# Attention block with routed two-layer FFN: V as the stationary operand of the values' products, sums of the probabilities and the norms' factors on GpSimd

## The edit

In `values` the two heads of a key tile are now done together: V (128 keys x 64) is the stationary operand, the slot of probabilities (512 columns) moves, head 0 into partitions 0 to 63 and head 1 into partitions 64 to 127 of the bank of the query half. The result is already turned. POOL adds up the probabilities of the key tiles, both heads at once, in `psum`; the step `oT` multiplies a block of ones by those sums, which gives the denominator in every partition of a head, and DVE takes the reciprocal and multiplies. POOL also makes the factors of the four norms (variance to 1/sqrt, three Newton steps). The bank of `dgather_a` and `dgather_b` that DVE emptied is emptied by ACT. `STEADY` has another order.

```diff
-ONE_FILL = {"xnT": "AD", ... "oT": "AD", ... "dgather_a": "AD", "dgather_b": "AD"}
+ONE_FILL = {"xnT": "AD", ... "oT": "DD", ... "dgather_a": "AA", "dgather_b": "AA"}
...
@@ ScalarE, scores
                             act.wait_ge(S["pv_filled"], n + 1 - RING)
+                            act.wait_ge(S["probs_summed"], sums((n - RING) // HEADS))
...
-                elif step == "oT" and i == 0:
-                    act.wait_ge(S["ring_filled"], CLOSED[step, b, i])
-                    copy(oT[:, 0:BANK], ring_bank(step, b, i)).then_inc(S["ring_by_A"], 1)
@@ VectorE
-                elif step in NORM_SLOT and i == 1:
-                    factors(step)
...
-                elif step == "values" and i % (HEADS * T) >= HEADS * (T - 1):
-                    ...
-                    chain.then(V.reciprocal(rden[:, 4 * qh:4 * qh + 4, h:h + 1], o[:, :, DH:VW]))
-                    V.tensor_tensor(heads[:, 4 * qh:4 * qh + 4, h, :], o[:, :, 0:DH], rden[...].broadcast_to([P, 4, DH]),
-                                    ALU.mult).then_inc(S["heads_ready"], 1)
-                elif step == "oT" and i == 1:
-                    V.tensor_copy(oT[:, BANK:N], filled(step, b, i)).then_inc(S["ring_by_D"], 1)
+                elif step == "oT":
+                    sums_spread = filled(step, b, i)
+                    dve.wait_ge(S["pv_filled"], KEYS * b + HEADS * T * (i + 1))
+                    half = oT[:, BANK * i:BANK * i + BANK]
+                    chain.then(V.reciprocal(half, sums_spread))
+                    V.tensor_tensor(half, half, banks[2 + i][:, :], ALU.mult).then_inc(S["ring_by_D"], 1)
@@ GpSimd
+            for step, b, i in PROGRAM:
+                if step == "values" and i % 2 == 1:
+                    ...
+                    pool.wait_ge(S["probs_ready"], KEYS * b + i + 1)
+                    now = pT[:, (i - 1) % RING:(i - 1) % RING + 2, :]
+                    ...
+                    R.tensor_tensor(psum[qh][:, :, :], had, now, ALU.add).then_inc(S["probs_summed"], 1)
+                elif step in NORM_SLOT and i == 1:
+                    ...
+                    pool.wait_ge(S[step + "_stats"], b + 1)
+                    chain.then(R.tensor_scalar(pv[:, :], mv[:, slot, :, 1], a, c, ALU.mult, ALU.add))
+                    chain.then(R.tensor_scalar(ps[:, :].bitcast(I32), pv[:, :].bitcast(I32), -0.5, float(0x5F3759DF), ALU.mult, ALU.add))
+                    for k in range(3):
+                        chain.then(R.tensor_tensor(pt[:, :], ps[:, :], ps[:, :], ALU.mult))
+                        chain.then(R.tensor_tensor(pt[:, :], pt[:, :], pv[:, :], ALU.mult))
+                        chain.then(R.tensor_scalar(pt[:, :], pt[:, :], -0.5, 1.5, ALU.mult, ALU.add))
+                        chain.then(R.tensor_tensor(rstd if k == 2 else ps[:, :], pt[:, :], ps[:, :], ALU.mult))
+                    chain.then(R.tensor_tensor(pt[:, :], mean, rstd, ALU.mult))
+                    R.tensor_scalar(factor[:, slot, 1, :], pt[:, :], -1.0, None, ALU.mult).then_inc(S[step + "_ready"], 1)
@@ TensorE
                 elif step == "values":
...
-                    for q in range(4):
-                        for j in range(2):
-                            last = M(banks[2 + h][G * j:G * j + G, VW * q:VW * q + VW], pT[:, i % RING, P * q + G * j:P * q + G * j + G],
-                                     vv[b % 2][:, kt, h, :], start=(kt == 0 and q == 0), stop=(kt == T - 1 and q == 3))
-                    last.then_inc(S["pv_filled"], 1)
+                    for h in range(HEADS):
+                        M(banks[2 + qh][DH * h:DH * h + DH, :], vv[b % 2][:, kt, h, :], pT[:, (i - 1 + h) % RING, :], start=(kt == 0), stop=(kt == T - 1))\
+                            .then_inc(S["pv_filled"], 1)
                 elif step == "oT":
...
-                    for t in range(4):
-                        last = nc.tensor.transpose(bank[:, P * t:P * t + P], heads[:, 4 * i + t, :, :].rearrange("p h d -> p (h d)"), ident)
+                    for h in range(HEADS):
+                        last = M(bank[DH * h:DH * h + DH, :], ones[:, :], psum[i][:, h, :], start=True, stop=True)
```

More of the change, by code:

```diff
@@ L19 @@
 HEADS, DH = 2, 64
-VW = DH + 1
 T = N // P
@@ L58 @@
 for _word in """
[L59 to L71, removed]
@@ L72 @@
-norm_y.3/1 scores.2/2 dstage2.2 norm_y.4/1 norm2.0/1 values.2/2
+norm2.0 norm1.0/2 dstage2.3/-1 values.3/1 scores.4/1 dstage2.4/-1 values.4/1 dstage2.5/-1 norm2.1 values.5/1 norm2.2 norm2.3
+scores.5/1 values.6/1 dstage2.6/-1 dstage2.7/-1 values.7/1 xt.0 xt.1 scores.6/1 xq.0 values.8/1 norm1.1/2 end.0/-1 logits.0
+top2.0 xq.1 scores.7/1 end.1/-1 values.9/1 route.0 values.10/1 norm1.2/2 prob.0 values.11/1 gather_a.0 gather_b.0 values.12/1
+gather_b.1 norm1.3/2 gather_b.2 scores.8/1 values.13/1 values.14/1 spread.0 gather_b.3 gather_b.4 values.15/1 gather_b.5 xnT.0/2
@@ new lines @@
+gather_b.6 values.16/1 scores.9/1 end.2/-1 gather_b.7 gather_a.1 values.17/1 gather_a.2 stage1.0 qkv.0/2 gather_a.3 values.18/1
+gather_a.4 scores.10/1 stage1.1 gather_a.5 qkv.1/2 gather_a.6 values.19/1 gather_a.7 stage1.2 scores.11/1 end.3/-1 xnT.1/2
+qkv.2/2 stage2.0 values.20/1 qkv.3/2 values.21/1 gelu.0 stage2.1 stage2.2 gelu.1 turn.0 qkv.4/2 scores.12/1 stage1.3 values.22/1
+qkv.5/2 values.23/1 gelu.2 values.24/1 turn.1 stage2.3 gelu.3 scores.13/1 turn.2 turn.3 values.25/1 oT.0/1 qkv.6/2 dlogits.0
@@ new lines @@
+dlogits.1 dlogits.2 dlogits.3 scores.14/1 values.26/1 qkv.7/2 end.4/-1 dlogits.4 dlogits.5 dlogits.6 dlogits.7 scores.15/1
+values.27/1 values.28/1 top2.1 route.1 kT.0/2 values.29/1 dgather_a.0 values.30/1 dgather_a.1 prob.1 dgather_a.2 dgather_a.3
+values.31/1 dgather_a.4 rms.0/2 dgather_a.5 dgather_b.0 oT.1/1 dgather_a.6 spread.1 wo.0/1 qT.0/2 qT.1/2 dgather_b.1 dgather_b.2
+wo.1/1 kT.1/2 dgather_b.3 norm_y.0/1 dgather_a.7 dgather_b.4 dgather_b.5 scores.0/2 dstage1.0 norm_y.1/1 dstage1.1 dgather_b.6
@@ L73 @@
+dgather_b.7 scores.1/2 dstage1.2 norm_y.2/1 norm_y.3/1 dstage1.3 values.0/2 scores.2/2 dstage2.0 dstage2.1 values.1/2 values.2/2
+scores.3/2 dstage2.2 norm_y.4/1
 """.split():
@@ L122, in emptied_by @@
     return [(step, i, ONE_FILL[step][i % 2])] if step in ONE_FILL else []
-ONE_FILL = {"xnT": "AD", "qkv": "AA", "kT": "AD", "qT": "AD", "oT": "AD", "wo": "DD", "xt": "AA", "logits": "DD", "route": "DD", "spread": "DD",
-            "gather_b": "DD", "gather_a": "DD", "dgather_a": "AD", "dgather_b": "AD"}
+ONE_FILL = {"xnT": "AD", "qkv": "AA", "kT": "AD", "qT": "AD", "oT": "DD", "wo": "DD", "xt": "AA", "logits": "DD", "route": "DD", "spread": "DD",
+            "gather_b": "DD", "gather_a": "DD", "dgather_a": "AA", "dgather_b": "AA"}
 IN_PAIRS = {"stage1", "stage2", "dstage1"}
@@ L179, in build_program @@
         k_scale = [sb(f"k_scale{i}", [P, T, HEADS]) for i in range(2)]
-        vv = [sb(f"vv{i}", [P, T, HEADS, VW]) for i in range(2)]
+        vv = [sb(f"vv{i}", [P, T, HEADS, DH]) for i in range(2)]
         kT = sb("kT", [P, N])
@@ L184, in build_program @@
         y = sb("y", [P, T, C])
-        heads = y[:, :, :].rearrange("p t (h d) -> p t h d", h=HEADS)
-        oT = xnT
+        psum = [sb(f"psum{i}", [P, HEADS, BANK]) for i in range(QH)]
+        ones = sb("ones", [P, DH])
+        oT = sb("oT", [P, N])
         x2 = [sb(f"x2{i}", [P, T, C]) for i in range(2)]
@@ L220, in build_program @@
         rv = sb("rv", [P, 4 * T])
-        rden = sb("rden", [P, T, HEADS])
+        ps, pt, pv = sb("ps", [P, T]), sb("pt", [P, T]), sb("pv", [P, T])
         ms, bits = sb("ms", [P, 4]), sb("bits", [P, 2], I32)
@@ L234, in build_program @@
         names = ["norm1_ready", "norm1_applied", "norm_y_ready", "norm_y_applied", "norm2_ready", "norm2_applied", "end_ready", "end_applied",
-                 "qkv_ready", "squares_ready", "squares_summed", "q_scaled", "scores_filled", "probs_ready", "pv_filled", "heads_ready", "x2_ready", "xq_ready",
+                 "qkv_ready", "squares_ready", "squares_summed", "q_scaled", "scores_filled", "probs_ready", "pv_filled", "probs_summed", "x2_ready", "xq_ready",
                  "ring_filled", "ring_by_A", "ring_by_D", "gap_ready", "gap_exp", "hot_ready",
-                 "spread_ready", "gelu_ready", "hid_turned", "out_ready", "out_stored", "dve_chain"]
+                 "spread_ready", "gelu_ready", "hid_turned", "out_ready", "out_stored", "dve_chain", "pool_chain",
+                 "norm1_stats", "norm_y_stats", "norm2_stats", "end_stats"]
         S = {n: sem(n) for n in names}
@@ L248, in v_tile, with sums @@
         def v_tile(b, t):
-            return vv[b % 2][:, t, :, 0:DH]
+            return vv[b % 2][:, t, :, :]
+        def sums(j):
+            return (T - 1) * (j // T) + max(j % T, 1)
         def ring_bank(stage, b, i):
@@ L384, in set_up @@
                 dve.wait_ge(s_attw, 112)
-                for i in range(2):
-                    setup(V.memset(vv[i][:, :, :, DH:VW], 1.0))
+                setup(V.memset(ones[:, :], 1.0))
```

(67 more changed lines are left out.)

## The program it belongs to

```python
xn = _layernorm(x, ln_g, ln_b)                       # of a layernormed x
q, k, v = (split_heads(xn @ W.T) for W in (Wq, Wk, Wv))   # 2 heads of 64
q = _rmsnorm(q, q_gamma) * SCALE
k = _rmsnorm(k, k_gamma)
sim = jnp.einsum('bhid,bhjd->bhij', q, k)
attn = jax.nn.softmax(sim, axis=-1)
out = jnp.einsum('bhij,bhjd->bhid', attn, v)
out = out.transpose(0, 2, 1, 3).reshape(b, n, DIM) @ Wo.T + bo
...
x = x + _layernorm(out)
x = x + _layernorm(ffn(_layernorm(x)))   # ffn: per token of 1024 values (128 tokens a batch), top 2 of 64 experts,
                                         # Y = A[idx] @ xs @ B[idx].T, up (32x32 to 64x64), gelu, down (64x64 to 32x32)
```

## The kernel as it stood

| | before |
|---|---|
| time, median of 3 runs | 871.77 us (870.33 to 876.13) |
| profiled execution: time, span | 875.47 us, 873.7 us |
| mean granted clock of PE | 0.921 |
| PE busy | 728.8 us (83% of the span) |
| PE weight loads busy | 523.3 us (60%) |
| DVE busy | 680.3 us (78%) |
| ACT busy | 459.7 us (53%) |
| POOL busy | 0.2 us (0%) |
| chain that ended last | PE 65%, DVE 19%, issue 9%, ACT 5% |

### One profiled run, no edit

The page is one execution under the profiler, slowest core; times in us unless marked ns, Lnnn a source line. Parts: engine busy times, 40 slices in busy tenths (PEclk is TensorE's granted clock), DMA queues, the critical chain, the costliest instruction groups (busy, mean ns, idle before and its releaser), DMA issues.

```text
span 873.7 us, 45473 instructions
## 1 busy us (share of the span) xinstructions
PE 728.8 (83%) x20896; PEld 523.3 (60%) x20896; DVE 680.3 (78%) x1921; ACT 459.7 (53%) x905; POOL 0.2 (0%) x4
## 2 busy tenths in 40 slices
PE   3689899989899998989998889989998969767561
PEld 2356466866577665756676656856675547644550
DVE  3886778779789797789888877879887766887643
ACT  4366575647375664566564745576565516320411
POOL 0000000000000000000000000000000000000000
PEclk9699899999999999999999999999999989856775
DMA  9500000000000100010001000010000000000000
GB/s 229 183 2 2 25 2 5 4 28 4 4 4 4 52 3 4 4 53 3 5 4 52 3 3 5 4 52 3 5 4 29 2 4 5 28 2 4 3 28 25
DMA packets 4862, 19.22 MB, mean 22 GB/s; under 512 B 1088, under 2 KB 1600, under 8 KB 4032
## 3 DMA queue, kind: packets, MB, share of 16 engines
q1 hardware_dynamic: 4672, 16.32, 6.1%
HBM read 12.13 MB, written 4.19 MB: 19 GB/s over the span
## 4 chain that ended last, share of the span: by engine, by line
PE 65%; DVE 19%; issue 9%; ACT 5%; DMA 0%; DVEq 0%; ACTq 0%
PE bank L640 14%; PE bank L649 13%; PE ring L721 6%; PE ring L778 5%; PE ring L620 4%; PE ring L602 3%; PE ring L735 3%; PE ring L747 3%; PE ring L761 3%; PE ring L606 3%; DVE bn L421 2%; DVE tok L572 2%; ACT pT L329 2%; DVE gb L556 2%; DVE tok L563 1%
## 5 line engine op out<-in xcount | busy, mean ns | idle before, releaser
L329 ACT ACTIVATE pT<-bank,shift,k_scale 128x512 f32<-128x512 f32 x256 | 185.4, 775 | 214.2 <-PE bank L640 213.9
L640 PE MATMUL bank<-qT,kT 64*128 64x512 f32 x512 | 167.0, 674 | 9.3 <-ACT pT L329 8.5
L649 PEld LDWEIGHTS bank<-vv,pT 128*64 128x64 f32 x4096 | 133.8, 140 | 46.3 <-issue 36.9
L649 PE MATMUL bank<-vv,pT 128*64 128x65 f32 x4096 | 150.5, 227 | 9.5 <-issue 7.3
L778 PEld LDWEIGHTS ring<-ga,tok 64*32 64x32 f32 x4096 | 47.3, 121 | 62.5 <-issue 61.8
L778 PE MATMUL ring<-ga,tok 64*32 64x32 f32 x4096 | 54.5, 209 | 34.1 <-issue 27.9
L721 PEld LDWEIGHTS ring<-gb,xq 32*32 32x32 f32 x4096 | 51.0, 143 | 40.7 <-DVE ga L556 16.3
L721 PE MATMUL ring<-gb,xq 32*32 32x64 f32 x4096 | 56.9, 245 | 18.8 <-issue 12.3
L640 PEld LDWEIGHTS bank<-qT,kT 64*128 64x128 f32 x512 | 48.2, 192 | 40.7 <-ACT pT L329 24.4
L556 DVE STREAM_TRANSPOSE ga<-ring 128x512 f32<-128x512 f32 x64 | 64.7, 1075 | 3.6 <-PE ring L606 3.6
L556 DVE STREAM_TRANSPOSE gb<-ring 128x512 f32<-128x512 f32 x64 | 59.7, 1044 | 0.3
(11 more groups left out here) (121 smaller groups left out, 1081.7 us busy)
## 6 DMA issues: line engine op xcount, KB each, us to landing
xin<-in_x SPq DMA_DIRECT2D x8, 512.0 KB, 3.4
out<-ydn SPq DMA_DIRECT2D x8, 512.0 KB, 3.0
wdn<-in_w_down SPq DMA_DIRECT2D x1, 2048.0 KB, 22.9
gb<-in_a_up SPq DMA_DIRECT2D x2, 512.0 KB, 8.7
gb<-in_b_up SPq DMA_DIRECT2D x2, 512.0 KB, 12.2
ga<-in_a_down SPq DMA_DIRECT2D x2, 512.0 KB, 15.3
ga<-in_b_down SPq DMA_DIRECT2D x2, 512.0 KB, 18.7
bdn<-in_bias_down SPq DMA_DIRECT2D x1, 512.0 KB, 23.4
```

The costliest lines, as they stand in the source:

```text
L329: A.activation(pT[:, n % RING, :], banks[h][:, :], ACT.Exp, bias=shift[:, 0:1], scale=k_scale[b % 2][:, i % T, h:h + 1]).then_inc(S["probs ...
L640: M(banks[h][:, :], kT[DH * h:DH * h + DH, kt * P:(kt + 1) * P], qT[DH * h:DH * h + DH, qh * BANK:(qh + 1) * BANK], start=True, stop=True) ...
L649: last = M(banks[2 + h][G * j:G * j + G, VW * q:VW * q + VW], pT[:, i % RING, P * q + G * j:P * q + G * j + G], vv[b % 2][:, kt, h, :], st ...
```

## Forecast, written ahead of the run

PE was taken to set the pace, busy for 728.8 of 873.7 us. From 872 us, +5 for PE's work and -25 for DVE's relief (21) and the new order (4) gave 852 us, range 828 to 882 us with 8 chances in 10.

## On the chip

The kernel now needs 5.9% more time.

| | before | after |
|---|---|---|
| time, median | 872.06 us (4 runs) | 922.15 us (4 runs, 916.06 to 925.5) |
| ratio | | 1.0591 (95% interval 1.0549 to 1.0633) |
| profiled execution: time, span | 875.47, 873.7 us | 919.70, 917.9 us |
| PE, DVE, ACT busy | 728.8, 680.3, 459.7 us | 738.8, 666.5, 507.8 us |
| POOL busy | 0.2 us | 382.3 us |

The kernel is 50 us slower. The three lines on PE's idle time are sums over PE's entries in the list of waits. The span of the profiled execution grew by 44.2 us. PE is busy for only 10 us more; it waits 60 us longer for DVE and 6 us longer for ACT, and its issue gaps are 35 us shorter (that the number of matmuls, 17312 records for 20896, is why these shrank is argued, not shown).

What follows compares the result with a forecast made beforehand.

Steps and rivals of the forecast that it cites:

- a reciprocal runs at the pace of a copy, 0.7 us: On DVE, 16 reciprocals and 16 products of 512 columns were put at some 0.7 us each, 22 us together.
- The danger on POOL: Slow POOL sums and norm steps deliver `pT` slots and factors late, giving about 890 us; slower by over 1% had 0.19.
- The relief of DVE: Norm steps, copies, old divisions and turned copies leave DVE; net of reciprocals and products, it loses about 110 of 680 us.
- The worth of that relief: By DVE's 19% of the chain that ended last, about 110 us less DVE work saves about 21 us.
- PE's own work: Values' and ones' products on PE: grows by up to 20 us, or stays level if overlap is better; counted as +5 us.
- the values' upper bound: Values' products on PE at the scores' 1.30 us a pair, against 1.23 us with issue gaps, add about 8 us.
- The new order: The new order of steps lets heavy PE work be spread better, put at 4 us saved.

## Looking back

### Why the prediction was wrong

The forecast was 852 us, with a range of 828 to 882 us, and the kernel takes 922.15 us: the direction was missed. The main cause of the measured outcome is work on DVE that PE has to wait for, from two sources: POOL's sums hold up instructions of DVE, and DVE's reciprocals of 512 columns take nearly five times what was assumed. With 96 of POOL's 112 sums narrowed from 512 to 8 columns a head the kernel took 881.98 us, 40 us less; with the 16 reciprocals replaced by copies it took 892.12 us, 30 us less; with both it took 835.88 us, 86 us less and 4.6% below the kernel before. (These variants leave out part of the softmax denominator, or the division by it; they price the parts and are no kernels to use.) Of the 77 us between the spans of the kernel after and of the last variant, 53.5 us are PE's waits for DVE (92.5 and 39.0 us) and 19.6 us its own busy time, at a granted clock of 0.910 and 0.928.

- **The step "a reciprocal runs at the pace of a copy, 0.7 us" failed.** It took 3352 ns against 687 ns for a copy of the same shape (measured in the variant with copies), so 16 of them put 16 x 2.67 = 43 us on DVE that the sum did not hold, and PE waited 26.1 us for what follows them. The row it rested on, 169 ns for 4 columns, shows an instruction made up nearly of its fixed time and says little on 512 columns: (3352 - 169) / 508 = 6.3 ns a column, against 687 / 512 = 1.3 ns for the whole copy. The Trainium skill, in "VectorE: DVE Perf Modes", section "First, the fixed hardware budget", describes the reciprocal as an iterated divide with a repeat count of 8; the trace agrees in kind, with 4.9 times the time of the copy.
- **The danger on POOL was seen as lateness, and it was a hold-up of DVE.** The step for the other side said that slots and factors would come late, to about 890 us. In the kernel after, ACT waited for slots 3.9 us in all, and for factors 59.2 us, less than the 66.1 us of the kernel before; the steps for a norm (16, not 15) took 4.5 us on POOL where nothing held them up. Instead some DVE instructions that work on memory outside PSUM alone lasted to the end of the POOL sum beside them: a cast of two columns went from 170 to 976 ns in the mean, because the 6 of 16 that started inside a sum took up to 2351 ns. Sums put into the kernel before, with a result that nobody reads, gave 966.88 us against 882.29 us when narrow, with 80.8 us more DVE busy time. The Trainium skill, "SBUF — State Buffer", section "SBUF: two separate sides", says that the port pair which VectorE and GpSimd share is "an exclusive lock, not a bandwidth split", taken for a whole instruction by a DVE instruction in a two-port mode or with two SBUF inputs, or by one of GpSimd. The runs agree: operations with two inputs in memory, casts and the wide copies there were held up, and additions with an input from PSUM were not (682 ns after, 684 ns before for the hidden values' bias), nor were statistics and reductions with one input in memory (279 and 413 ns beside wide and narrow sums alike). That the copies and casts run in a two-port mode no run here shows.
- **The relief of DVE was right by itself.** About 110 us were forecast. With both costs taken out DVE is busy for 579.8 us, 100.5 us less than before; as built it was 666.5 us, 13.8 us less. The two costs ate 87 of the 100 us.
- **The worth of that relief, 19% of the DVE time, is not borne out.** With both costs out the time fell to 835.88 us, 40 us below before, where 20 us were forecast, but not by the way that was named: PE's waits for DVE were 39.0 us there, against 32.1 us in the kernel before. The span is 32.8 us shorter, and what fell on PE are its issue gaps, from 62.7 to 29.3 us, of which the prediction counted only the 7 us of the values' products, and its busy time, from 728.8 to 719.2 us. What part DVE's relief, the order and the fewer, longer matmuls each have in that was not separated. That this variant lies inside the forecast range is luck as far as the relief goes.
- **PE's own work was near.** The prediction took 1.30 us for a pair of products of 512 columns, as for the scores, and counted +5 us. The values' pair took 1.12 us and the ones' pair 1.10 us, so by busy time the values' products became 6.6 us shorter and the denominators' 7.4 us longer than the turning they replace: about level. (The 8 us that it gave as the values' upper bound set the new pair's busy time against the old one's with issue gaps; by busy time on both sides it would have been 16 us.)
- **The new order**, credited with 4 us, was far more for the changed kernel: with the old order it took 1038.47 us, 116 us more. What it would do to the kernel before was not measured.

### What to carry to other kernels

Work moved to POOL is not free for DVE even where nobody waits for its result. Look at which of DVE's instructions work on memory alone with two inputs, or cast or copy there, how small they are and whether another engine waits for them, and expect each that starts inside a POOL instruction to last until about that one's end; a cast of 0.17 us became one of up to 2.35 us here, while reductions and statistics in memory kept their durations. A duration read from a 4-column row is mostly a fixed cost; before a rare operation is scaled a hundredfold, ask for a row at a comparable width. When groups of DVE that a diff doesn't touch change their mean duration, suspect contention: their minimum and maximum durations next to a timeline find the partner. And check a gain against the waits that it was to shorten: the share of an engine in the chain did not say what relieving it was worth.

### What the runs showed of the hardware that was not expected

- DVE's reciprocal of 128 x 512 from PSUM takes 3348 to 3358 ns in all 16 cases, while one of 128 x 4 takes 169 ns.
- POOL's addition of 128 x 1024 float32 takes 2.37 us in the mean, and on 8 columns an instruction takes 0.20 us at its shortest. The Trainium skill, "GPSIMD Engine Reference", section "Elementwise — side-by-side cycle accounting", gives 4497 ns for 2048 columns, and half that width took about half that time here.
- The hold-up goes both ways. In the kernel before with sums added, POOL's sum below starts while an addition of DVE with two inputs in memory is in work, and takes 2.98 us, where the sum before it took 2.35 us; it ends as if it had begun some 0.15 us before the addition's end.

```profile
506.36 1.22 DVE L517 TENSOR_TENSOR qk<-qk,rs 128x1024 f32<-128x1024 f32 x1
506.80 2.98 POOL L598 TENSOR_TENSOR psum<-psum,pT 128x1024 f32<-128x1024 f32 x1 [0.60 <-ACT pT L334]
```

- Narrowing the same 96 of 112 sums is worth 84.6 us in the kernel before and 40 us in the kernel after. A likely reason, not tested by itself, is that the kernel before still had the norms' small steps on DVE, with two inputs in memory each: one group of them lengthened from 172 to 312 ns in the mean.
- The clock followed PE's idle time. These windows of the kernel after (window, its length and PE's busy time, then the busy times of PE's weight loads, DVE, ACT and POOL, the granted clock, DMA's share and GB/s) are from the first pass of the pipeline:

```profile
105.00:110.00 5.00, 2.17 (x14) 1.87 (x16) 4.85 (x11) 0.00 (x0) 0.00 (x0) 0.81 0.00 0
110.00:115.00 5.00, 4.08 (x8) 1.01 (x5) 1.49 (x13) 1.75 (x3) 2.40 (x13) 0.50 0.00 0
115.00:120.00 5.00, 4.72 (x9) 1.29 (x8) 0.58 (x1) 5.00 (x12) 3.17 (x5) 0.50 0.00 0
```

PE is busy for 2.17 of 5 us while DVE is busy for 4.85 us, and for the next 10 us the granted clock is 0.50, the lower level of 1.2 GHz. The kernel before has a shallower dip at that place (0.63 and 0.68 between 100 and 110 us). Over the span it is 0.910 in the kernel after and 0.928 with both costs taken out; in the kernel before with sums added it is 0.876, against 0.905 with the narrow ones, and PE was busy for 775.1 us against 743.0 us with the same products. So waits cost PE some speed besides the wait itself.
